# Softmax reciprocals of an attention loop: from a PSUM transpose to a row through DRAM

### What is the reference?

```python
q = concat([cp @ W_qc, rope(cp @ W_qr)])        # per head, 128 + 64
k = concat([c @ W_kc, rope(x @ W_kr)])
scores = einsum('bhqd,bhkd->bhqk', q, k) * scale
scores = where(causal, -inf, scores)
probs = softmax(scores, axis=-1)                # over the keys
attn = einsum('bhqk,bhkd->bhqd', probs, v)
out = (attn + io).reshape(b, s, NH * D_V) @ W_o
```

### Which lines change?

The reciprocals no longer go through GpSimd, TensorE, PSUM and ScalarE. At the start of each batch SyncE issues a transfer that writes 128x8 reciprocals to DRAM, one element of 4 bytes at a time. After half of the batch's 16 transfers, it waits for that write and issues two transfers that read the rows back, each spread over 64 partitions of rT. VectorE's `context` waits for those. Bank M holds query products alone. ScalarE copies a query product out of M at the start of units 3, 5, 7 and 9, ahead of the unit's exponentials instead of behind them. TensorE's query product would come ahead of a `weigh` of the same unit, but no unit has both. VectorE takes the first group's reciprocals in unit 4 instead of 5, and the edge cast moves from unit 8 to 9.

```diff
-EDGE_AT = 8
-SUMS_AT = {1: 2, 0: 8}
+EDGE_AT = 9
...
-M_TURN = [("sums", 1), ("query", 0, 0), ("query", 1, 0), ("query", 0, 1), ("sums", 0), ("query", 1, 1)]
+M_TURN = [("query", 0, 0), ("query", 1, 0), ("query", 0, 1), ("query", 1, 1)]
...
+        rows = nc.dram_tensor("rsum_rows", (2, GT, 2, P), F32, kind="Internal").ap()
...
+            def row_out(g, group):
+
+                sp.wait_ge(rsum_ready[group], g + 1)
+                sp.dma_start(rows[group].rearrange("t h q -> q (t h)"), rsum[:, group, :, :].rearrange("p t h -> p (t h)"),
+                             allow_slow_non_contiguous=True).then_inc(row_written[group], 16)
+
+            def row_back(g, group):
+
+                sp.wait_ge(row_written[group], 16 * (g + 1))
+                if g > 0:
+                    sp.wait_ge(c_free, c_group(g - 1, group) + 1)
+                for h in range(2):
+                    sp.dma_start(rT[64 * h:64 * h + 64, group, :].rearrange("p (t q) -> p t q", t=GT),
+                                 rows[group, :, h, :].partition_broadcast(64)).then_inc(row_spread[group], 16)
+
-            def spread_keys(j):
+            def spread_keys(g, j):
 
                 src, dst = stage[j], pT[j]
                 for turn in range(4):
+                    if turn == 0:
+                        row_out(g, j)
+                    if turn == 2:
+                        row_back(g, j)
                     for b in range(4):
                         s = (b + turn) % 4
                         sp.dma_start(dst[32 * s:32 * s + 32, b * SLOT:(b + 1) * SLOT],
...
-            def spread(n, group):
-
-                pool.wait_ge(rsum_ready, n + 1)
-                wide = rsum[:, group, :, :].unsqueeze(3).to_broadcast([P, GT, 2, 64])
-                one = ones[:, 0:1].unsqueeze(2).unsqueeze(3).to_broadcast([P, GT, 2, 64])
-                pool.tensor_tensor(rwide[:, :, :, :], wide, one, ALU.mult).then_inc(rwide_ready, 1)
-                pool.wait_ge(rwide_ready, n + 1)
...
                 for u in range(UNITS):
+                    if u in NEXT_AT and not last:
+                        h, half = NEXT_AT[u]
+                        query_copy(rotation(g + 1, h, half), h, half, m_count(g, ("query", h, half)))
                     act.wait_ge(negmax_ready, UNITS * g + u + 1)
...
                     for h in UNIT[u][1]:
                         exponential(u, h)
-                    if u == SUMS_AT[1] and not first:
-                        drain((M, m_full, m_free, m_count(g, ("sums", 1))), rT[:, 1, :], lambda bank: bank[:, :])
...
-                    if u in NEXT_AT and not last:
-                        h, half = NEXT_AT[u]
-                        query_copy(rotation(g + 1, h, half), h, half, m_count(g, ("query", h, half)))
...
-                    if u == SUMS_AT[0]:
-                        drain((M, m_full, m_free, m_count(g, ("sums", 0))), rT[:, 0, :], lambda bank: bank[:, :])
...
-            def sums_turn(group, prior):
-
-                pe.wait_ge(m_free, prior)
-                pe.wait_ge(rwide_ready, group + 1)
-                for t in range(GT):
-                    mm = pe.transpose(M[:, t * P:(t + 1) * P], rwide[:, t, :, :].rearrange("p h n -> p (h n)"), ident[:, :])
-                mm.then_inc(m_full, 1)
...
-            def context(g, group, r_prior):
+            def context(g, group):
 
                 dve.wait_ge(c_full, c_group(g, group) + 1)
-                dve.wait_ge(m_free, r_prior + 1)
+                dve.wait_ge(row_spread[group], 32 * (g + 1))
...
-                    if u == 5:
+                    if u == 4:
                         group_sums(0, EXPS * g + exps_until(MERGED - 1))
```

More of the change, by code:

```diff
@@ L108 @@
 M_ORDER = [("gate", 0, 0), ("gate", 0, 1)]
-M_TURN = [("sums", 1), ("query", 0, 0), ("query", 1, 0), ("query", 0, 1), ("sums", 0), ("query", 1, 1)]
+M_TURN = [("query", 0, 0), ("query", 1, 0), ("query", 0, 1), ("query", 1, 1)]
 def m_count(g, key):
[L114 to L120, removed]
+    return len(M_ORDER) + g * len(M_TURN) + M_TURN.index(key)
 C_ORDER = [("bias", 0, i) for i in range(4)] \
@@ L180, in build @@
         wraw = wq_room[:, :].rearrange("p (c k n) -> p c k n", c=CHUNKS, k=KD)
-        wcp_base = base()
         wcp = sb("wcp", [P, KD, 2 * P])
@@ L224, in build @@
         rsum = sb("rsum", [P, 2, GT, 2])
-        rwide = sb_over("rwide", [P, GT, 2, 64], wcp_base, F32)
         rT = sb("rT", [P, 2, BANK])
@@ L298, in build @@
         scores_ready, negmax_ready, probs_ready = sem("scores_ready"), sem("negmax_ready"), sem("probs_ready")
-        rsum_ready, rwide_ready = sem("rsum_ready"), sem("rwide_ready")
+        rsum_ready = [sem(f"rsum_ready{i}") for i in range(2)]
+        row_written, row_spread = [sem(f"row_written{i}") for i in range(2)], [sem(f"row_spread{i}") for i in range(2)]
         staged, landed, outer_done = sem("staged"), [sem(f"landed{j}") for j in range(BATCHES)], sem("outer_done")
@@ L324, in m_use @@
                 return mr.use(key)
-            return M, m_full, m_free, m_count(PAIRS - 1, ("last", 1)) + 1 + key[2]
+            return M, m_full, m_free, m_count(PAIRS - 1, M_TURN[0]) + key[2]
         def c_use(key):
@@ L405, in body @@
                     sp.wait_ge(outer_done, g)
-                spread_keys(0)
+                spread_keys(g, 0)
                 sp.wait_ge(staged, UNITS * g + BATCH_END[1])
                 sp.wait_ge(c_full, cr.n if first else c_group(g - 1, 1) + 1)
-                spread_keys(1)
+                spread_keys(g, 1)
             for g in range(PAIRS - 1):
@@ L542, in body @@
                 first = isinstance(g, int) and g == 0
-                if not first:
-                    spread(2 * g - 1, 1)
                 if not last:
@@ L554, in body @@
                         query_rotate(rotation(g + 1, h, 0), h, 0, m_count(g, ("query", h, 0)))
-                spread(2 * g, 0)
-                if not last:
                     query_rotate(rotation(g + 1, 0, 1), 0, 1, m_count(g, ("query", 0, 1)))
@@ L564, in _ @@
             body(PAIRS - 1)
-            spread(2 * PAIRS - 1, 1)
             pool.wait_ge(scores_ready, UNITS * (PAIRS - 1) + MERGED)
@@ L754, in _ @@
             body(PAIRS - 1)
[L755 to L758, removed]
+            for c in range(CHUNKS):
                 high_weights(c, wexp_again)
@@ L1146, in body @@
                     scores(u)
-                    if u in VALUES_AT and not first:
-                        weigh(g - 1, VALUES_AT[u])
                     if u in NEXT_AT and not last:
@@ L1153, in body @@
                         query(h, half, m_count(g, ("query", h, half)))
+                    if u in VALUES_AT and not first:
+                        weigh(g - 1, VALUES_AT[u])
                     if first:
@@ L1157, in body @@
                                 index_steps[name]()
[L1158 to L1161, removed]
             body(0)
@@ L1191, in _ @@
             project_early(1)
-            sums_turn(2 * PAIRS - 1, m_count(PAIRS - 1, ("last", 1)))
             weigh(PAIRS - 1, 0)
@@ L1440, in group_sums @@
                 dve.wait_ge(probs_ready, n)
-                dve.reciprocal(rsum[:, group, :, :], sums[:, group, :, :]).then_inc(rsum_ready, 1)
-            def context(g, group, r_prior):
+                dve.reciprocal(rsum[:, group, :, :], sums[:, group, :, :]).then_inc(rsum_ready[group], 1)
+            def context(g, group):
                 dve.wait_ge(c_full, c_group(g, group) + 1)
-                dve.wait_ge(m_free, r_prior + 1)
+                dve.wait_ge(row_spread[group], 32 * (g + 1))
                 flat = ctxT[:, :, :].rearrange("p g n -> p (g n)")
@@ L1483, in body @@
                             turn_blocks(g - 1, v)
-                    if u == 5:
+                    if u == 4:
                         group_sums(0, EXPS * g + exps_until(MERGED - 1))
                     if u == CONTEXT_AT[0] and not first:
-                        context(g - 1, 0, m_count(g - 1, ("sums", 0)))
+                        context(g - 1, 0)
                     if u == CONTEXT_AT[1] and not first:
-                        context(g - 1, 1, m_count(g, ("sums", 1)))
+                        context(g - 1, 1)
             body(0)
@@ L1507, in _ @@
             residual("early", 1)
-            context(PAIRS - 1, 0, m_count(PAIRS - 1, ("sums", 0)))
+            context(PAIRS - 1, 0)
             residual("late", 0)
@@ L1514, in _ @@
             residual("early", 3)
-            context(PAIRS - 1, 1, m_count(PAIRS - 1, ("last", 1)))
+            context(PAIRS - 1, 1)
             residual("late", 2)
```

### What did one profiled run look like?

The page is one execution under the profiler, slowest core; times in us unless marked ns, Lnnn a source line. Parts: engine busy times, 40 slices in busy tenths (PEclk is TensorE's granted clock), DMA queues, the critical chain, the costliest instruction groups (busy, mean ns, idle before and its releaser), DMA issues.

```text
span 455.0 us, 7842 instructions
## 1 busy us (share of the span) xinstructions
PE 426.0 (94%) x2668; PEld 331.8 (73%) x2668; DVE 319.4 (70%) x609; ACT 227.9 (50%) x478; POOL 205.2 (45%) x178
## 2 busy tenths in 40 slices
PE   7899999999979899999898998998999999999997
PEld 6688887478756677776676776776776788888885
DVE  4999996373737668659659757857677842689886
ACT  4420104685753766767767677668656523053000
POOL 2130015529373666676586576676672014322000
PEclk9899999997969999999999999999999999999999
DMA  8906002000070745854674584476457994000010
GB/s 276 434 32 173 1 23 95 1 1 0 1 194 15 188 106 125 208 139 103 173 180 105 131 208 116 118 182 157 119 139 188 288 236 100 0 2 0 24 46 25
DMA packets 18447, 52.90 MB, mean 116 GB/s; under 512 B 5488, under 2 KB 8056, under 8 KB 18040
## 3 DMA queue, kind: packets, MB, share of 16 engines
q1 hardware_dynamic: 18424, 52.60, 43.3%
HBM read 13.79 MB, written 1.05 MB: 33 GB/s over the span
## 4 chain that ended last, share of the span: by engine, by line
PE 56%; DVE 15%; SPq 12%; issue 5%; ACT 5%; DMA 4%; POOL 1%; DVEq 1%; ACTq 0%; POOLq 0%
SPq L398 12%; PE C L1113 8%; PE S L1176 6%; PE S L824 5%; PE S L826 5%; PE S L825 5%; DVE room L1457 4%; DMA room<-room 3%; DVE x L1299 3%; PE S L1080 3%; PE S L1082 3%; PE S L1081 3%; DVE negmax L1467 2%; ACT room L714 2%; PE S L922 2%
## 5 line engine op out<-in xcount | busy, mean ns | idle before, releaser
L714 ACT ACTIVATE room<-S,negmax 128x256 f32<-128x256 f32 (+7 forms) x128 | 94.7, 745 | 80.4 <-DVE negmax L1467 64.2
L1467 DVE TENSOR_REDUCE negmax<-S 128x1 f32<-128x1024 f32 (+3 forms) x64 | 64.5, 1009 | 64.6 <-PE S L1085 64.6
L1457 DVE STREAM_TRANSPOSE room<-room 128x768 f32<-128x768 f32 (+4 forms) x96 | 91.3, 960 | 0.0
L1113 PE MATMUL C<-room,values 128*64 128x128 f32 (+1 forms) x864 | 67.6, 311 | 0.0
L1299 DVE SCALAR_TENSOR_TENSOR x<-S,wts,x 128x256 f32<-128x256 f32 x128 | 61.9, 484 | 7.7 <-PE S L826 3.8
L491 POOL TENSOR_TENSOR qT<-qT,cos_room 64x512 f32<-64x512 f32 x30 | 38.4, 1280 | 62.9 <-ACT swapped L669 52.8
L1113 PEld LDWEIGHTS C<-room,values 128*64 128x64 f32 x864 | 51.7, 137 | 12.6 <-issue 0.7
L824 PE MATMUL S<-whi,xhi 128*128 128x512 f32 x128 | 52.2, 408 | 0.6 <-DVE x L1299 0.5
L825 PE MATMUL S<-wlo,xhi 128*128 128x512 f32 x128 | 51.2, 400 | 0.0
L826 PE MATMUL S<-whi,xlo 128*128 128x512 f32 x128 | 51.1, 399 | 0.0
L1080 PE MATMUL S<-k_hi,q_hi 128*128 128x512 f32 (+3 forms) x128 | 48.8, 382 | 1.4 <-POOL q_lo L549 1.0
(11 more groups left out here) (194 smaller groups left out, 762.2 us busy)
## 6 DMA issues: line engine op xcount, KB each, us to landing
room<-room SPq DMA_DIRECT2D x256, 144.0 KB, 2.8
wq_room<-in_expert_w SPq DMA_DIRECT2D x8, 512.0 KB, 6.3
room<-in_W_qc SPq DMA_DIRECT2D x1, 2048.0 KB, 11.9
room<-in_W_o SPq DMA_DIRECT2D x1, 2048.0 KB, 17.7
x<-in_x SPq DMA_DIRECT2D x4, 256.0 KB, 3.3
wq_room<-in_W_qr SPq DMA_DIRECT2D x1, 1024.0 KB, 5.8
ctxT<-in_W_idx SPq DMA_DIRECT2D x1, 1024.0 KB, 4.7
out<-x SPq DMA_DIRECT2D x3, 256.0 KB, 2.1
```

The source lines that it names most:

```text
L714: act.activation(slots(stage[j])[:, :, h, at:at + w, :].rearrange("p a k n -> p k a n"), S[u % 3][:, from_col:from_col + w * P].rearrange( ...
L1113: mm = pe.matmul(cols[64 * h:64 * h + 64, t0:t0 + count, :], values[:, kt, :], blocks.rearrange("p a t n -> p t a n"), start=(kt == 0 and ...
L1457: dve.transpose(out=blocks, in_=blocks).then_inc(staged, 1)
L1467: dve.tensor_reduce(negmax[:, u % 3, h:h + 1], S[u % 3][:, 0:w], AX.X, ALU.max, negate=True).then_inc(negmax_ready, 1)
```

### How long did it take before?

| | |
|---|---|
| median of 3 runs | 455.97 us (453.62 to 456.94) |
| the profiled execution's own time | 456.7 us |
| its span | 455.0 us |
| TensorE matmul busy | 426.0 us (94%) |
| VectorE busy | 319.4 us (70%) |
| ScalarE busy | 227.9 us (50%) |
| GpSimd busy | 205.2 us (45%) |
| granted TensorE clock, mean | 0.981 |
| DMA packets, bytes | 18447, 52.90 MB |

### What was predicted before the run?

TensorE bounds the loop, but after the change transfers bind: 32.1 less 1.6, plus 3, less 2 gives about 31.4 us a pair. Gaining 0.7 us on 7 pairs, 5 us, it predicted 451 us, range 441 to 468.

### What happened to the run time?

Slower: a run takes 17.7% more time than it did.

The changed kernel takes 537.5 us (median of 4 runs, 531.3 to 540.0) against 455.1 us before: a ratio of 1.1767, 95% interval 1.1685 to 1.1849. The profiled execution took 538.6 us, its span is 536.9 us, and its mean granted TensorE clock is 0.901 (0.981 before). One of the four runs, the one of 540.0 us, counts as slow, over 1.5% above the fastest, and the ratio goes by the other three, whose median is 536.4 us.

What follows compares the result with a forecast made beforehand.

Steps and rivals of the forecast that it cites:

- TensorE bounds the loop, and gains about 3 us a pair: Attention loop: TensorE busy 29.69 of 32.14 us; fewer transposes and waits save about 3 us a pair, if nothing else binds.
- the transfers come next: Batches of 16 block transfers: they bind next, with 2.2 us to spare in one batch and about 1.6 in the other.
- a pair by its transfers comes to 31.4 us: Loop pair: 32.1 us less 1.6, with 3 more for the batch and 2 less in the units between.
- the element write lands in 3 us and stalls nothing: Start of each batch: 1024 elements land in some 3 us, no stall, about 1 us of delay for transfers behind.
- The slower case that I named: Write takes 9 us, SyncE stands still mid-batch: pair 34 to 35 us, kernel about 473; slower by over 1% had 0.27.
- the end cancels out: End of the loop: the longer last batch and the missing transposes about cancel.

### Why the prediction of 451 us was wrong

**The main cause.** Twice a pair the change writes 1024 elements of 4 bytes, each on its own, from SBUF to DRAM, in front of the 16 block transfers that TensorE needs next. That write lands after 10.2 us. With the same 4 KB written as 128 runs of 32 bytes, and all else left, the kernel took 455.6 us instead of 537.5. About 51 us of the loss are the element writes holding the DMA engines: the write alone, without any wait or read-back, took 486.3 us, against 435.1 us with no row at all. About 52 us more are what SyncE's wait for the row and the two read-backs cost in the middle of the batch: with them moved behind its last transfer the kernel took 485.7 us. Most of that too comes from the late landing: with the contiguous row, write, wait and read-backs stood where they are, and together they cost 20.5 us. The relief of TensorE, about 20 us, was on the other side of the account.

**That TensorE bounds the loop, and gains about 3 us a pair: right.** With no row at all, neither written nor read back, a pair fell from 32.14 to 29.53 us, by 2.6 us, and the kernel took 435.1 us, 4.15% less than before. That is the whole of the gain that was there to be had.

**That the transfers come next: right, and they came sooner than I counted.** I gave the first batch of a pair 1.6 us to spare, by the time at which ScalarE writes its staging area again. But TensorE reads the landed blocks first. Before the change, these rows of the timeline (start, us, engine, line, operation) show it:

```profile
261.04 10.04 SPq L398 DMA_DIRECT2D room<-room  x16
274.17 2.38 PE L1113 MATMUL C<-room,values 128*64 128x256 f32 x24
```

The batch landed at about 273.9 by the same count (last issue over at 271.08, 2.8 us to land), so by this estimate it had only 0.3 us to spare. The consumer that comes first counts, and I took the other one.

**That a pair by its transfers comes to 31.4 us: right in kind, but for another kernel, and too low there too.** The sum was 32.1 us, less 1.6 of slack, with 3 for a longer batch, less 2 in the units between two batches (its terms add up to 31.5). With the row written contiguously, a kernel without a standstill, the pair took this (windows view: stretch, length, busy us by engine, clock, DMA share, GB/s):

```profile
259.02:292.36 33.34, 30.45 (x212) 22.96 (x210) 22.73 (x29) 21.21 (x49) 19.76 (x17) 0.95 0.65 158
```

The first batch took 14.3 us and not 12.8 (261.04 to 273.9 before), so it grew by 1.5 us and not by 3. The slack was 0.3 us and not 1.6. And nothing came off the units between: from TensorE's first read of the batch to the next first batch it was 19.0 us before (274.17 to 293.19) and 19.0 us here (273.34 to 292.36), as the 24 matmuls behind a wait of 2.15 us took 3.51 us, at a granted clock of 0.66, and not 2.38. The kernel took 455.6 us, within the range that I gave, but 4.6 us above the 451 us; that it came so close owes something to luck, as too high a price for the batch made up in part for too much slack and too much taken off the units.

**That the element write lands in 3 us and stalls nothing: the step that failed.** I took it from a load of 1024 KB that landed in 5.8 us and that I counted as 4096 packets of 256 bytes. It was no match: it read DRAM into SBUF, and the profile has it in large packets. From 35 to 37 us of the kernel before, where its data moves, there are these, of some 4 KB each:

```profile
DMA packets 151, 0.62 MB, mean 309 GB/s; under 512 B 0, under 2 KB 0, under 8 KB 151
```

The change writes to DRAM, in 1024 pieces of 4 bytes, and that landed after 10.2 us, and held the transfers behind it for some 4 us. The same elements sent to SBUF landed in 2.4 us and the kernel took 440.9 us, so 3 us would have done for that target; for DRAM it was too low by a factor of about three.

**The slower case that I named, a write of 9 us, SyncE standing still, and 473 us in all, had part of the cause right and was priced too low.** It gave a pair 34 to 35 us, and 40.1 were measured. It counted SyncE's standstill, and two things were missing. First, the DMA engines themselves are held: with no wait on SyncE at all, a batch still took 16.1 us instead of 12.3. In the changed kernel one took 19.7 us (297.22 to 316.93): 3.8 us of SyncE's standstill, 1.7 us of issues and 1.5 us of later landing of the last transfer; the rest, 12.7 us, is what a batch took before. Second, TensorE came back from its long wait at half its clock. This is the stretch right behind its wait of 7.8 us in the changed kernel, windows view (a DMA share adds up whole packets and can pass 1):

```profile
277.10:281.70 4.60, 4.55 (x25) 2.77 (x25) 0.00 (x0) 2.70 (x10) 2.54 (x2) 0.50 1.05 50
```

The granted clock is 0.50, that is 1.2 and not 2.4 GHz, after the engine had done nothing for 7.83 us. The same 24 matmuls took 4.54 us and not 2.38, 2.2 us more in this pair. The count closes: 31.8 us of a pair by its transfers (32.1 less the slack of 0.3), 7.1 us for the longer batch (19.9 us, 257.14 to about 277.1, and not 12.8), 2.2 us for the clock and 1.1 us less for the work that is gone make 40.0 us, and 40.1 were measured. It is the count of one pair; the six of the loop took 42.9 us in the mean, and SyncE's standstill, 63.1 us in 14 waits, is 4.5 us in the mean.

**That the end cancels out: wrong.** I let the longer last batch and the missing transposes cancel. Behind the edge cast of the last pair that has one, the changed kernel needs 21.5 us more. TensorE waited there twice for a batch, 15.4 us up to 408.10 and 10.1 us up to 455.10, where it waited for none before. Ahead of the first of these waits the write of the row took 11.9 us and the batch's last transfer 9.8 us; ahead of the second, 11.2 and 11.0 us. Why they are longer there than in the middle of the loop (10.2 us for the write in the median, and 4.4 us for the last transfer of the batch from 297.22) no run shows. It isn't the reload of the expert weights, which was issued at 415.69 and was over by 424.5.

**Still open:** what about a write of 4 bytes to DRAM holds the engines. The kernel's elements are also neighbours of other partitions' elements in DRAM, and the contiguous row changed the size of a piece, the number of pieces and their neighbourhood. Elements set far apart in DRAM were not tried. Nor was a form that writes the row contiguously and turns it in the read-back: the contiguous run leaves the turning out. How the 51.8 us split between SyncE's standstill and the two read-backs in front of the batch's second half was not run apart either; with the contiguous row, its write, the issues and the read-backs together cost 20.5 us.

### What carries over to other kernels?

A transfer of few bytes isn't a cheap one: count its pieces, their size and above all where they are written, and price it from a transfer of the same direction. If a turned layout must pass through DRAM, look for a form whose writes are contiguous, keep element pieces within SBUF, and don't let a queue that feeds the bounding engine wait in the middle of a batch for such a write; moving that wait and the read-backs behind the batch brought back 51.8 us. And slack is counted to the first reader of the data, not to the most visible one.

### What did the runs show of the hardware that was not expected?

- The DMA engines' records show the elements in under 1 us, at 6 to 7 GB/s. The standstill comes 2 us later, in the middle of the large transfers behind them, and lasts 3.6 to 4.8 us. A look at the write's own packets would not have shown its cost.
- 1024 pieces of 4 bytes landed in 2.4 us in SBUF and in 8.2 us in DRAM (medians of 16), with nothing else changed. As 128 pieces of 32 bytes in DRAM the row landed in 1.4 us.
- SyncE's issue of the 1024 elements took 0.37 to 0.52 us, less than the 0.59 us of a block transfer: the issue time doesn't tell of the pieces either.
